# A DeepFM scorer on one core: tile 14 gathered row by row, left-over terms on GpSimd, direct gathers placed earlier

**Profiler page.** One profiled execution on the slowest core, in us unless ns is written; L12 is line 12 of the kernel. 1 busy time (PEld: TensorE's weight loads), 2 busy tenths in 40 slices (PEclk: granted clock), 3 DMA queues, 4 the chain that ended last, 5 costly groups with the idle time before them and its releaser, 6 DMA issues.

```text
span 247.7 us, 2584 instructions
## 1 busy us (share of the span) xinstructions
PE 85.7 (35%) x454; PEld 58.3 (24%) x454; DVE 112.7 (46%) x423; ACT 34.9 (14%) x76; POOL 102.2 (41%) x120
## 2 busy tenths in 40 slices
PE   0100000001211000000000086004997999899995
PEld 0000000001111000000000054002775676566653
DVE  5911410299996000020000991200977888698431
ACT  3020000000000000000000010000222434434343
POOL 6777777000177777657771677771000000000000
PEclk9999999999999999999999999999999999999998
DMA  2421111000011111101110011110000000000000
GB/s 52 59 42 15 15 14 13 5 2 1 1 16 14 14 14 14 14 6 15 14 14 6 9 15 16 16 14 6 0 3 2 3 0 2 0 2 3 3 0 4
DMA packets 8104, 2.82 MB, mean 11 GB/s; under 512 B 6238, under 2 KB 8062, under 8 KB 8084
## 3 DMA queue, kind: packets, MB, share of 16 engines
q0 software_dynamic: 3392, 1.80, 7.3%
q10 hardware_dynamic: 2928, 0.44, 1.0%
q1 hardware_dynamic: 1764, 0.38, 0.8%
HBM read 2.60 MB, written 0.01 MB: 11 GB/s over the span
## 4 chain that ended last, share of the span: by engine, by line
another core or an unknown queue 36%; DVE 29%; PE 21%; issue 9%; DMA 1%; ACT 1%; DVEq 0%; SPq 0%
PE xt L954 7%; PE sums L997 7%; DVE to_slot L666 5%; DVE to_sample L813 2%; DVE moved L670 2%; DVE rests L530 2%; PE end_bank L1011 2%; PE end_bank L1019 2%; DVE top_place L526 1%; PE sums L967 1%; DVE pool L828 1%; DVE tables L811 1%; PE xt L942 1%; DMA idx<-in_r_idx 1%
## 5 line engine op out<-in xcount | busy, mean ns | idle before, releaser
L441 POOL DMA_INDIRECT direct<-in_rows,direct_row x60 | 56.8, 947 | 19.0 <-issue 18.0
L441 POOL DMA_INDIRECT pool<-in_rows,pool_row x45 | 42.5, 944 | 46.2 <-DVE pool_row L695 30.4
L954 PE MATMUL xt<-to_sample,pool 128*114 128x256 f32 x106 | 30.9, 418 | 1.5 <-DVE pool L834 1.5
L1109 ACT COPY x<-xt 114x512 f32<-114x512 f32 (+3 forms) x37 | 19.0, 519 | 83.5 <-issue 28.3
L997 PE MATMUL sums<-x,w_win 114*82 114x256 f32 x106 | 28.8, 391 | 3.9 <-ACT x L1109 3.7
L942 PE MATMUL xt<-ident,direct_wide 128*114 128x128 f32 x32 | 7.6, 370 | 61.7 <-issue 61.6
L813 DVE TENSOR_SCALAR to_sample<-tables,sample 128x256 f32<-128x256 f32 x53 | 25.1, 474 | 0.0
L954 PEld LDWEIGHTS xt<-to_sample,pool 128*114 128x114 f32 x106 | 19.4, 193 | 9.0 <-issue 4.9
L942 PEld LDWEIGHTS xt<-ident,direct_wide 128*114 128x114 f32 x32 | 5.6, 240 | 65.8 <-issue 65.2
L997 PEld LDWEIGHTS sums<-x,w_win 114*82 114x82 f32 x106 | 16.0, 156 | 10.7 <-ACT x L1109 5.1
L1095 ACT COPY direct_wide<-direct 128x128 f32<-128x128 f32 (+2 forms) x9 | 2.6, 288 | 98.8 <-issue 98.8
(11 more groups left out here) (156 smaller groups left out, 118.7 us busy)
## 6 DMA issues: line engine op xcount, KB each, us to landing
direct<-in_rows SPq DMA_DIRECT2D x288, 0.1 KB
direct<-in_rows ACTq DMA_DIRECT2D x96, 0.1 KB
direct<-in_rows,direct_row POOLq DMA_INDIRECT x60
pool<-in_rows,pool_row POOLq DMA_INDIRECT x45
w_win<-in_W ACTq DMA_DIRECT2D x17, 24.0 KB
idx<-in_r_idx SPq DMA_DIRECT2D x1, 208.0 KB
w_rows<-in_W SPq DMA_DIRECT2D x1, 88.0 KB
single_at<-single_byte SPq DMA_DIRECT2D x3, 0.5 KB
```

What stands on the lines that cost most here:

```text
L441: nc.gpsimd.indirect_dma_start(out=rows, out_offset=None, in_=rows_dram, in_offset=bass.IndirectOffsetOnAxis(ap=numbers, axis=0)).then_inc ...
L954: last = nc.tensor.matmul(xt[k % 2][0:X_ROWS, j * SPAN:(j + 1) * SPAN], lhsT=pool[:, v, TURN], rhs=to_sample[:, m % AHEAD, j, :], start=Tr ...
L1109: nc.scalar.copy(x[k % 2][0:rows, 0:width], xt[k % 2][0:rows, 0:width]).then_inc(x_kept, 1)
```

**Old kernel.**

| | before |
|---|---|
| time, median of 3 runs | 249.6 us (248.4 to 250.06) |
| the profiled execution's own time | 249.43 us |
| span of its trace | 247.7 us |
| PE busy | 85.7 us (35%) |
| DVE busy | 112.7 us (46%) |
| GpSimd (POOL) busy | 102.2 us (41%) |
| ScalarE (ACT) busy | 34.9 us (14%) |
| software DMA queue (GpSimd's gathers) | 3392 packets, 1.80 MB |
| hardware queues q10 and q1 | 2928 and 1764 packets, 0.44 and 0.38 MB |

**Task.**

```python
f_ix = jnp.arange(F)[None, :]                       # idx: 2048 x 26
linear_term = fm_bias + lin_w[f_ix, idx].sum(axis=1)
e = fm_emb[f_ix, idx]                               # 2048 x 26 x 16
sum_of_square = (e.sum(axis=1) ** 2).sum(axis=-1)
square_of_sum = (e * e).sum(axis=(1, 2))
fm_out = linear_term + 0.5 * (sum_of_square - square_of_sum)
d = dnn_emb[f_ix, idx].reshape(B, F * E)            # 2048 x 416
h = jax.nn.relu(d @ W1 + b1)                        # 64
h = jax.nn.relu(h @ W2 + b2)                        # 32
dnn_out = (h @ W3 + b3)[:, 0]
return jax.nn.sigmoid((jnp.stack([fm_out, dnn_out], axis=1) @ Wf + bf)[:, 0])
```

**Modification.** Tile 14 has all four direct fields fetched row by row: 512 single-row DMAs, the first 296 by SyncE, the next 104 by ScalarE ahead of its loop, the last 112 by ScalarE between units 2 and 29, five a unit. The branch for left-over terms moves from DVE (in the middle of its units) to GpSimd (after all its gathers), written in operations that GpSimd has; SyncE reads the count and releases `left_ready`. TensorE adds `left_wide` for every half right after the half is opened. The 17 loads of `w1_win` become one. The blocks of eight direct gathers stand behind columns 16, 23 and 31.

```diff
-    SINGLES = [(SINGLE_TILE, i) for i in range(3)]
+    SINGLES = [(SINGLE_TILE, i) for i in range(DIRECT)]
+    BY_SP, SP_AHEAD, ACT_FIRST = 296, 96, 104
     BATCH = 32
-    BY_ACT = 32
+    PER_UNIT, UNIT_BATCH = 5, 28
+    BETWEEN = len(SINGLES) * P - BY_SP - ACT_FIRST
+    BATCH_UNITS = 1 + -(-UNIT_BATCH // PER_UNIT)
...
-    PAUSES = {19: [8, 9], 29: [10, 11], 39: [12, 13], COLS - 1: [14]}
+    PAUSES = {16: [8, 9], 23: [10, 11], 31: [12, 13], COLS - 1: [14]}
...
-    LEFT_AT = 11
-    LATE = 4
+    FINISH_FROM = 12
...
+    BETWEEN_FROM = 2
+    BETWEEN_TO = BETWEEN_FROM + BATCH_UNITS * (BETWEEN // UNIT_BATCH)
...
-        def fetch_singles(engine, start, stop):
-            numbers = [engine.alloc_register(f"number{b}") for b in range(BATCH)]
-            for j, (t, i) in enumerate(SINGLES):
+        def load_bytes(engine, numbers, first):
+            for j in range(first // P, (first + len(numbers) - 1) // P + 1):
                 engine.wait_ge(single_made[j], 16)
...
+            engine.load(numbers, single_at[:, first:first + len(numbers)])
+
+        def fetch_single(engine, number, r):
+            j, p = divmod(r, P)
+            t, i = SINGLES[j]
+            byte = bass.RuntimeValue.of_register_unchecked(number, min_val=0, max_val=4 * F * V * ROW)
+            engine.dma_start(direct[p:p + 1, t, i, :].bitcast(U8), row_bytes[:, bass.ds(byte, 4 * ROW)]
+                             ).then_inc(single_landed[j], 16)
+
+        def fetch_singles(engine, start, stop, numbers):
+            for first in range(start, stop, len(numbers)):
+                n = min(len(numbers), stop - first)
+                load_bytes(engine, numbers[:n], first)
+                for b in range(n):
+                    fetch_single(engine, numbers[b], first + b)
...
-            fetch_singles(sp, 0, P - BY_ACT)
+            numbers = [sp.alloc_register(f"number{b}") for b in range(BATCH)]
+            fetch_singles(sp, 0, SP_AHEAD, numbers)
+
+            sp.wait_ge(left_zeroed, 1)
+            sp.wait_ge(left_known, 1)
+            left = sp.value_load(left_i[0:1, 0:1], min_val=0, max_val=B * S)
+            with sp.If(left > 0):
+                sp.wait_ge(left_filled, 1)
+            sp.sem_inc(left_ready, 1)
+            fetch_singles(sp, SP_AHEAD, BY_SP, numbers)
...
-                gp.wait_ge(left_rows_made, 1)
-                for f in range(S):
...
+                add_left()
+            gp.sem_inc(left_filled, 1)
...
-                if k == LEFT_AT:
-                    dve.wait_ge(left_zeroed, 1)
-                    left = dve.value_load(left_i[0:1, 0:1], min_val=0, max_val=B * S)
-                    with dve.If(left > 0):
-                        add_left()
-                    dve.sem_inc(left_ready, 1)
...
-            pe.wait_ge(w1_loaded, 16 * (1 + len(LOWS)))
+            pe.wait_ge(w1_loaded, 16 * 2)
...
-                    if k == OPENS[h] and h >= LATE:
-                        last = add_left(h, False)
+                    if k == OPENS[h]:
+                        last = add_left(h)
...
-                if k in FINAL[:LATE]:
-                    last = add_left(FINAL.index(k), True)
...
-            for i, f in enumerate(LOWS):
-                act.dma_start(w1_win[TERMS:X_ROWS, i, 0:D1], W1[f * E:(f + WIN) * E, :]).then_inc(w1_loaded, 16)
+            windows = bass.AP(W1.tensor, W1.offset, [[D1, WIN * E], [E * D1, len(LOWS)], [1, D1]])
+            act.dma_start(w1_win[TERMS:X_ROWS, :, 0:D1], windows).then_inc(w1_loaded, 16)
...
-            fetch_singles(act, P - BY_ACT, P)
+            numbers = [act.alloc_register(f"number{b}") for b in range(BATCH)]
+            fetch_singles(act, BY_SP, BY_SP + ACT_FIRST, numbers)
...
+            def fetch_between(k):
+                batch, n = divmod(k - BETWEEN_FROM, BATCH_UNITS)
+                at = BY_SP + ACT_FIRST + batch * UNIT_BATCH
+                if n == 0:
+                    load_bytes(act, numbers[:UNIT_BATCH], at)
+                else:
+                    for b in range(PER_UNIT * (n - 1), UNIT_BATCH if n == BATCH_UNITS - 1 else PER_UNIT * n):
+                        fetch_single(act, numbers[b], at + b)
+
             for k in range(NEAR):
                 put(k)
                 keep(k)
+                if BETWEEN_FROM <= k < BETWEEN_TO:
+                    fetch_between(k)
```

More of the change, by code:

```diff
@@ L58, in deepfm_kernel @@
     FIRST = 2
+    ROUND = float(1 << 23)
     assert V < KEY and CELLS * KEY < 1 << 24 and TILES % (2 * HT) == 0 and HT * P <= 256
@@ L71, in deepfm_kernel @@
     LOWS = sorted({low(c, h) for c, h in VISITS})
+    assert LOWS == list(range(len(LOWS)))
     assert all(GSTEP * (h // 2) <= c < GSTEP * (h // 2) + GCOLS for c, h in VISITS)
@@ L95, in deepfm_kernel @@
     SINGLE_TILE = TILES - 2
-    SINGLES = [(SINGLE_TILE, i) for i in range(3)]
+    SINGLES = [(SINGLE_TILE, i) for i in range(DIRECT)]
     assert (1 + F * V) * ROW < 1 << 24
+    BY_SP, SP_AHEAD, ACT_FIRST = 296, 96, 104
     BATCH = 32
-    BY_ACT = 32
+    PER_UNIT, UNIT_BATCH = 5, 28
+    BETWEEN = len(SINGLES) * P - BY_SP - ACT_FIRST
+    BATCH_UNITS = 1 + -(-UNIT_BATCH // PER_UNIT)
+    assert BETWEEN % UNIT_BATCH == 0
+    assert all(n % 4 == 0 for n in (BY_SP, SP_AHEAD, ACT_FIRST, BATCH, UNIT_BATCH))
     PAIR = 2
@@ L127, in deepfm_kernel @@
     CLOSES = [max(k for k in range(N) if h in halves_of[k]) for h in range(NH)]
-    LEFT_AT = 11
-    LATE = 4
+    FINISH_FROM = 12
     FINAL = []
     for h in range(NH - 1):
-        FINAL += [max([CLOSES[h]] + [k + 2 for k in FINAL[-1:]] + [LEFT_AT + 1])]
+        FINAL += [max([CLOSES[h]] + [k + 2 for k in FINAL[-1:]] + [FINISH_FROM])]
     FINAL += [N - 3, N - 1]
@@ L142, in deepfm_kernel @@
     BEYOND = len(PARTS) - 3
+    BETWEEN_FROM = 2
+    BETWEEN_TO = BETWEEN_FROM + BATCH_UNITS * (BETWEEN // UNIT_BATCH)
+    assert BETWEEN_TO <= NEAR
     assert FINAL[BEYOND] == NEAR - 1 and all(k + 3 < NEAR for k in FINAL[:BEYOND])
     assert all(UNITS[k][0] == "visits" for k in range(NEAR, NEAR + 3))
-    assert all(FINAL[h] < OPENS[h + 4] for h in range(NH - 4)) and OPENS[LATE] > LEFT_AT + 1
+    assert all(FINAL[h] < OPENS[h + 4] for h in range(NH - 4))
     AHEAD = 4
@@ L263, in deepfm_kernel @@
         half_no = sb("half_no", [P, NG, CELLS])
-        left_place = sb("left_place", [P, NG, CELLS], U32)
-        left_col = sb("left_col", [P, NG, CELLS], U32)
+        left_place = sb("left_place", [P, NG, CELLS])
+        left_col = sb("left_col", [P, NG, CELLS])
         left_a = sb("left_a", [P, NG, CELLS])
@@ L268, in deepfm_kernel @@
         left_c = sb("left_c", [P, NG, CELLS])
+        left_t = sb("left_t", [P, NG, CELLS])
         left_low = sb("left_low", [P, NG, CELLS])
@@ L352, in deepfm_kernel @@
         left_stepped = sem("left_stepped")
-        left_added = sem("left_added")
+        left_filled = sem("left_filled")
         sample_made = sem("sample_made")
@@ L443, in fetch, with left_step, left_settle, by_cell @@
                                              ).then_inc(semaphore, 16)
+            left_steps = [0]
+            def left_step(ins):
+                ins.then_inc(left_stepped, 1)
+                left_steps[0] += 1
+            def left_settle():
+                gp.wait_ge(left_stepped, left_steps[0])
+            def by_cell(t):
+                return t[:].rearrange("p (g d) f q -> p g (d f q)", d=2)
+            def over_halves(table):
+                return table[:].rearrange("p f q -> p (f q)").unsqueeze(1).broadcast_to([P, NH, HCELLS])
@@ new lines, in by_half, with add_up, add_left @@
+            def by_half(t):
+                return t[:].rearrange("p g (d k) -> p (g d) k", d=2)
+            def add_up(out, terms):
+                w = E // 2
+                while w > 1:
+                    left_step(nc.gpsimd.tensor_tensor(terms[..., 0:w], terms[..., 0:w], terms[..., w:2 * w], ALU.add))
+                    left_settle()
+                    w //= 2
+                left_step(nc.gpsimd.tensor_tensor(out, terms[..., 0:1], terms[..., 1:2], ALU.add))
+            def add_left():
+                left_step(nc.gpsimd.tensor_scalar(left_place[:], places[:], 1 / P, (P - 1) / (2 * P), ALU.mult, ALU.add))
+                left_settle()
+                gp.wait_ge(left_tables_made, 2)
+                left_step(nc.gpsimd.tensor_scalar(left_col[:], left_place[:], ROUND, ROUND, ALU.add, ALU.subtract))
+                left_step(nc.gpsimd.tensor_scalar(left_c[:], half_no[:], -PACE / 4, float(-1 - 4 * FIRST), ALU.mult,
+                                                  ALU.add))
+                left_settle()
+                left_step(nc.gpsimd.tensor_scalar(left_t[:], left_col[:], 4.0, None, ALU.mult))
+                left_settle()
+                left_step(nc.gpsimd.tensor_tensor(left_low[:], left_t[:], left_c[:], ALU.add))
+                left_settle()
+                left_step(nc.gpsimd.tensor_scalar(left_b[:], left_low[:], 0.0, float(S - WIN), ALU.max, ALU.min))
+                left_settle()
```

(89 more changed lines are left out.)

**Forecast.** Near column 33 the kernel was taken to wait for code and rows, from about 188 us for TensorE, fed by ScalarE's copies. 249.6 - 4 - 1.2 - 1.5 - 1.8 + 5 = 246.1, so 246 us, range 239 to 255.

**Outcome.** Run time went up by 2.3%.

The changed kernel is slower: 256.35 us median (252.76 to 258.1, 10 executions) beside 249.49 us (248.4 to 250.06, 10 executions) of the kernel before, ratio 1.0228 with a 95% interval of 1.0182 to 1.0274. The profiled execution took 254.84 us.

The account below looks back on a forecast made before the run.

Parts of the forecast that it names:

- GpSimd's hole before its last group of columns: GpSimd idle from 130.74 to 137.56 us before its last columns; eight direct gathers put there, 4 of 6.8 us counted as gain.
- ScalarE's DMAs: 112 single-row DMAs between ScalarE's copies: 1.6 us a unit against 1.15 us idle, 0.45 over in some eleven units, plus 5.
- The price that the forecast gave a single row while GpSimd gathers: Single-row DMA on ScalarE: 1.4 us (two steps of 0.7) with GpSimd active, 0.31 us with it quiet.
- The forecast's own worst case: DVE's decode moves back by ten microseconds and ScalarE paces every unit at 2.4 us: 254 us; slower by over 1%: 0.30.
- The left-over branch and its products: Branch leaves DVE's stream, minus 1.5 us; products of the first four halves move to the direct units' opening, minus 1.8.
- TensorE's idle 1.49 us: TensorE's idle time at 188.22 us, blamed on the left-over branch in DVE's stream; its removal counted as minus 1.5 us.
- One gather less: One GpSimd gather fewer, counted as minus 1.2 us.
- SyncE's eight further rows: SyncE issues eight more single rows, 2.5 us later at its end, just before tile 14 is read: counted as nothing.
- whether the engines wait for their instructions there, as I had supposed: Near column 33 the kernel was said to wait for code and rows, not for arithmetic; no size given.

**Why the prediction was wrong.**

Forecast were 246 us, a range of 239 to 255 and a faster kernel. Measured were 256.35 us, slower by 2.3%. The main cause of the longer time is the place of ScalarE's single-row DMAs: in each of 24 units it issues up to five of them between the copy of `x` and the copy of `direct_wide`, on which TensorE waits at the next direct unit. With that one copy moved ahead of the five DMAs, and all 112 DMAs kept, the kernel took 249.18 us beside 249.14 for the kernel before; with the 112 DMAs left out and a GpSimd gather in their stead it took 249.79 beside 249.18. What put the forecast off most is another step, that GpSimd's hole before its last group of columns can be filled: counted as minus 4 us, it cost 2.3.

**ScalarE's DMAs, counted as plus 5 us.** The size was right by luck (5.2 us) and the mechanism wrong. The forecast laid 1.6 us of DMAs against ScalarE's 1.15 us of idle time before a copy, and charged 0.45 us to each plain unit. But the copies of successive plain units mostly started 1.70 to 1.76 us apart (190.23, 191.93, 193.69 us), as TensorE alone sets it: 1.73 us without the DMAs. Where one came 2.22 us after the last (188.01, 190.23 us), as five issues took 2.04 us, TensorE still did not wait: its matmuls ran without a gap from 172.79 to 193.75 us. The five issues usually took 1.53 us and began 0.07 us after the start of a copy of 0.59 us, so they ran beside it as well as in the idle time. (The price that the forecast gave a single row while GpSimd gathers, 1.4 us, was also too low: in its row two such DMAs start 2.8 us apart. It played no part, as these 112 were issued from 174 us on, with GpSimd quiet.)

The loss was in the few units where ScalarE has a second thing to do for TensorE. TensorE's waits at the three direct units were 2.35, 1.03 and 1.58 us, against 0.80, 0.79 and 0.80 without the DMAs: 2.6 us. After the longest the clock fell. Between 196 and 206 us the granted clock was 0.83 on average, against 1.00, that is, part of the stretch (0.50 from 198 to 201 us) at 1.2 instead of 2.4 GHz; a turn took 2.05 instead of 1.03 us, and along the chain of waits four steps from 197.63 to 201.30 us took 0.99, 1.98, 0.70 and 0.44 us, where 0.55, 1.05, 0.43 and 0.44 are usual: 1.6 us. Together that is 4.2 of the 4.9 us between the profiled executions of the changed kernel (254.84 us) and of the one without the DMAs (249.92 us). Another 0.8 us lay ahead of the first of these waits (the last matmuls before it at 192.72 against 191.92 us); there the stretch at half speed behind TensorE's 12 us of idle time had lasted longer, and nothing ties that to the DMAs.

These waits are the loss in the changed kernel only: with the gathers back in their old order the 112 DMAs and SyncE's eight further rows cost as much, but at tile 14, as told below. And some 1.6 us of what the moved copy brought may be a gain of its own: with it TensorE's three waits were 0.83 us, none and none, less than without the DMAs.

The order of ScalarE's work explains it without any slow operation. The Trainium skill ("TensorE: Matmul & The Clock Gate", in the part on the array's architecture) calls ScalarE's queue a strict FIFO; the trace agrees for its copies and activations, the copy of `direct_wide` starting at 195.72 us, behind the DMAs that end at 195.29 and the activation that follows them in the program, and at 192.80 us, right behind the copy of `x`, where it stands ahead of them. A DMA issue is not bound to that queue in the same way: the first of the five began at 192.47 us, before the copy that stands ahead of it had started. "Perfetto Trace Analysis" of the Trainium skill ("What 'DMA-bound' means") counts an issuing engine whose sequencer track is solid with DMA slices as a limit of its own; ScalarE came near it, with 1.53 of 1.73 us, and yet in plain units TensorE did not wait.

**The hole in GpSimd's gathers, counted as minus 4 us.** This term had the wrong sign, and with 6.3 us it is most of the forecast's error. The forecast saw that DVE goes on only when GpSimd is quiet, and then counted a gain all the same. With the line that moves the gathers changed and nothing else, the decode came at 146.41 instead of 136.10 us, and the kernel took 251.5 instead of 249.2 us. Eight gathers more ahead of the decode put it off by 10.3 us, eight fewer brought it to 125.30 us. The 6.8 us were no room to fill: DVE's decode comes with the pause, 4.2 to 7.2 us after its start, and the pause moves with the gathers. The forecast's own worst case (254 us) had the shift of the decode right, but overrated its worth, and ScalarE did not pace every unit. GpSimd's last gather ended at 168 us in either order, and TensorE's steady work began near 173 us in both. The later start left the changed kernel with about two units more to do by then; without ScalarE's DMAs its turn of unit 13 came at 191.06 us with the new order and at 189.61 us with the old one. But with that line alone changed TensorE had caught up by that turn (189.79 against 190.07 us), and 2.1 us were lost all the same. The same line also moves three direct units forward, and TensorE's waits there were 0.80 us each instead of 0.59, 0.80 and none. So the two together cost 2.1 to 2.3 us, and how they share it stays open.

**The left-over branch and its products, counted as minus 1.5 and minus 1.8 us.** The sum was too large. Together with the one load of `w1_win`, and with the order of the gathers and the DMAs as before, they brought 1.8 us (247.26 us against 249.18). TensorE's idle 1.49 us, which the forecast put down to the branch, is gone in that kernel; what each part brings alone was not run.

**One gather less, counted as minus 1.2 us.** The last gather ended at 168.13 instead of 168.46 us. Nothing of 1.2 us arrived there, as the pause ahead of it grew from 6.8 to 8.6 us.

**SyncE's eight further rows, counted as nothing.** That held in the changed kernel only because TensorE was late. SyncE issued its last row at 237.1 us, against 231.4, and tile 14 was turned at 244.15 us. With the gathers back in their old order tile 14 was due earlier, and TensorE waited 3.47 us for it; it then ran at a granted clock of 0.58 (240 to 242 us) and 0.50 to the end. That made the whole loss against the same kernel without the 112 DMAs and the eight rows (252.7 against 247.26 us): until tile 14 the two were level. Eight more DMAs at 0.31 us make 2.5 us; the tenth register load, about 2.1 us, had not been counted.

The sum as measured, from the ratios, each uncertain by about 1 us: plus 5.2 for the DMAs between the copies with SyncE's eight rows and the gather saved, plus 2.3 for the order of the gathers and direct units, minus 1.8 for the rest, 5.7 us or 2.3%. The forecast had plus 5 and minus 1.2, minus 4, and minus 3.3.

**What to carry to other kernels.**

When work is put into an engine's idle time, the idle share is not the test. List what other engines wait for from it, and put the new work behind those, not ahead: here one small copy moved ahead of five DMAs made up for the whole cost of 112. A pause is free only if it moves nobody else, so look at who wakes in it before filling it. And when the middle of a kernel gets faster, ask what was just in time: SyncE's rows became the next limit. Costs that add up need not be the same cost: compare where two kernels part, not only their times.

**What the runs showed of the hardware.**

DVE, ScalarE and SyncE all but stand still in long stretches of GpSimd's gathers, with no dependency that the profile shows; it is not so in all of them, as DVE worked on from 136 to 148 us of the kernel before, with gathers from 137.56 us. DVE waited 27.2 to 29.4 us before its third decode, at 104.8 to 107.6 us in every trace, although TensorE's matmuls for it had ended long before (at 73.2 us in the kernel before). A single-row DMA took two steps of 0.7 us in such a stretch, often with as much between them (starts 2.8 us apart), and 0.31 us outside it. Stops of this kind ended within a few microseconds of a pause in the gathers, and moved with it in both directions (125, 136 and 147 us). That they follow the gathers is shown; whether the engines wait for their instructions there, as I had supposed, was not tried.

The lower clock came after the wait, not in it. TensorE idled for 2.35 us up to 196.10 us; the granted clock was still 1.00 from 196 to 197 us and 0.50 from 198 to 201 us, and the matmuls from about 197.6 to 201 us ran at half speed, which cost another 1.6 us. After the waits of 1.03 and 1.58 us in the same kernel it stayed at 1.00. The page can miss such a stretch: in the kernel before it shows 0.9 or above near 175 us, where matmuls took twice their usual time.
